# QKV, attention and projection as one pipeline over token slices, with the causal edge added by matmuls

**Profile.** How to read it: one execution, slowest core, us unless ns; L and a number is a source line. 1 busy time by engine, 2 the same in 40 slices (tenths; PEclk the granted TensorE clock), 3 DMA queues, 4 the chain that set the end, 5 groups by cost and what they waited for, 6 DMA issues and landing times.

```text
span 1656.5 us, 22357 instructions; the slowest of 8 cores (1612.4 to 1656.5 us)
## 1 busy us (share of the span) xinstructions
PE 1229.2 (74%) x6890; PEld 676.7 (41%) x6890; DVE 668.9 (40%) x1465; ACT 713.3 (43%) x1101; POOL 421.4 (25%) x448
## 2 busy tenths in 40 slices
PE   7999756776776776356655739888887887887875
PEld 2444322222222222113323427565655655655653
DVE  4111461332133031143455464454645455454635
ACT  2222256666575666311211105454543554454533
POOL 1000011212112111122112002535353533444422
PEclk9999878888798798767767659998999999999987
DMA  9310011011011010493222242105147326526162
GB/s 227 55 32 7 2 36 28 15 36 35 10 33 36 10 33 13 120 309 83 83 90 69 83 153 64 28 27 182 60 165 308 98 78 239 202 89 226 29 208 81
DMA packets 60361, 152.63 MB, mean 92 GB/s; under 512 B 27227, under 2 KB 36812, under 8 KB 55512
## 3 DMA queue, kind: packets, MB, share of 16 engines
q0 software_dynamic: 40800, 104.34, 20.3%
q1 hardware_dynamic: 18438, 34.29, 7.2%
q10 hardware_dynamic: 1010, 12.59, 2.2%
HBM read 213.89 MB, written 65.09 MB: 168 GB/s over the span
## 4 chain that ended last, share of the span: by engine, by line
PE 42%; DVE 17%; ACT 13%; issue 12%; DMA 7%; POOL 4%; another core or an unknown queue 3%; DVEq 1%; ACTq 0%; SPq 0%; POOLq 0%
ACT attAB L683 10%; PE pp L637 8%; PE pp L426 7%; PE pp L480 7%; PE pp L655 5%; DMA xg<-xb_d,ixX 4%; PE pp L518 3%; PE pp L439 3%; POOL attAB L1179 3%; PE pp L461 3%; PE pp L463 3%; DVE yb L1107 2%; DMA ytsl<-ys_d 2%; DVE gub L1134 2%
## 5 line engine op out<-in xcount | busy, mean ns | idle before, releaser
L683 ACT ACTIVATE attAB<-pp,consts_s 128x1024 bf16<-128x1024 f32 (+1 forms) x320 | 303.6, 984 | 199.6 <-PE pp L463 197.6
L637 PE MATMUL pp<-xT,wgu_s 128*128 128x256 bf16 x2944 | 347.9, 278 | 16.1 <-issue 9.5
L637 PEld LDWEIGHTS pp<-xT,wgu_s 128*128 128x128 bf16 x2944 | 290.0, 100 | 65.3 <-issue 23.1
L480 PE MATMUL pp<-attAB,vaug 128*65 128x512 bf16 (+3 forms) x640 | 197.6, 395 | 147.9 <-POOL attAB L1179 86.1
L655 PE MATMUL pp<-wd_s,aT 128*128 128x512 bf16 x736 | 194.6, 413 | 56.7 <-DVE aT L1138 45.7
L790 ACT ACTIVATE sgb<-pp,gsb 128x256 bf16<-128x256 f32 x184 | 88.3, 480 | 310.0 <-PE pp L637 215.4
L1179 POOL TENSOR_TENSOR attAB<-attAB,cmask_s 128x256 bf16<-128x256 bf16 x128 | 92.8, 733 | 479.6 <-ACT attAB L683 477.2
L480 PEld LDWEIGHTS pp<-attAB,vaug 128*65 128x65 bf16 x640 | 54.5, 121 | 278.8 <-issue 277.5
L903 DVE CAST ytst<-pp 65x1024 bf16<-65x1024 f32 x32 | 38.9, 1218 | 311.0 <-PE pp L480 310.5
L1134 DVE TENSOR_SCALAR gub<-gub 128x512 bf16<-128x512 bf16 x184 | 56.8, 309 | 240.5 <-ACT gub L794 222.8
L655 PEld LDWEIGHTS pp<-wd_s,aT 128*128 128x128 bf16 x736 | 70.8, 102 | 171.8 <-issue 115.8
(11 more groups left out here) (169 smaller groups left out, 1352.4 us busy)
## 6 DMA issues: line engine op xcount, KB each, us to landing
xr<-x_n POOLq DMA_DIRECT2D x16, 512.0 KB, 4.6
wgu_s<-wgu ACTq DMA_DIRECT2D x4, 2048.0 KB, 20.0
r_d<-x1f SPq DMA_DIRECT2D x16, 512.0 KB, 3.2
qswp<-qkraw SPq DMA_DIRECT2D x56, 128.0 KB, 2.4
ys_d<-ytst SPq DMA_DIRECT2D x64, 65.0 KB
xsl<-x_t POOLq DMA_DIRECT2D x4, 1024.0 KB, 13.3
wqk<-wqk SPq DMA_DIRECT2D x4, 1024.0 KB, 18.3
ytsl<-ys_d SPq DMA_DIRECT2D x8, 512.0 KB
```

Of the source, the lines that this page charges most:

```text
L480: i = pe.matmul(psy[0:65, h * 512 + o:h * 512 + 512], vaug[:, j * 1056 + (2 * c + h) * 66:j * 1056 + (2 * c + h) * 66 + 65], at[:, h * 512 ...
L637: k = pe.matmul(bank(n % 3)[:, gu * 256:(gu + 1) * 256], w[:, at:at + 128], x[:, c * 256:(c + 1) * 256], start=(c == 0), stop=(c == NCH - 1))
L683: act.activation(attAB[n % 3][:].rearrange("p (b t) -> p b t", t=512)[:, :, 0:w], P[n % 2][:].rearrange("p (b t) -> p b t", t=512)[:, :, 0:w],
```

**Old kernel.**

| what | us |
|---|---|
| median of 3 runs | 1662.35 (1660.59 to 1663.3) |
| the profiled execution, time | 1658.2 |
| its span (slowest core) | 1656.5 |
| TensorE busy | 1229.2 (74%) |
| ScalarE busy | 713.3 (43%) |
| VectorE busy | 668.9 (40%) |
| GpSimd busy | 421.4 (25%) |

**Task.**

```python
qkv = einsum('btc,cd->btd', x, W_attn) + b_attn
q, k, v = split(qkv); q, k = rope(q), rope(k)          # 16 heads of 64
att = where(causal, (q @ k.T) / sqrt(64), -inf)
y = softmax(att) @ v
x = layernorm(x + y @ W_proj + b_proj)
scores = x @ router_w.T + router_b
vals, idx = top_k(scores, 2); cw = softmax(vals)        # per token
out = sum over e of (swiglu(x @ gate_up_w[e].T + gate_up_b[e]) @ down_w[e].T + down_b[e]) * cw[e]
x = layernorm(x + out)
```

**Patch.** Keys are still kept for all tokens, but queries only for one slice of 512. The outer loop is now the query slice Q, the inner one the head pair c. A plan, made when the program is built, lists steps: one per score tile, plus some without a tile ahead and behind. To each step it gives units (work of TensorE that ends in one of two PSUM banks: q/k and v of the next slice, and of the slice before the spreading of the sums, the projection, the transposes, the router, the transposed shares and the bias of the experts) and notes (work of other engines). All engines walk the same list, each in its order. Q, k and v of slice 0 stand ahead of attention, and what follows attention for slice 3 stands behind it. W_attn is streamed in pieces for every slice. The outputs go from SBUF to SBUF, not by DRAM. The matmuls with v stand three steps behind the scores, with four buffers for the exponentials and one PSUM pair for the output. GpSimd's mask is gone: on an edge tile each head's scores get a matmul of the identity with a table of 0 and -1e30 on top. The weights of expert 0 are loaded during slice 3, those of expert 7 after the last tile. The key padding is replaced by two query tiles, each half zero.

```diff
+def _front_plan():
...
+    def front_of(Q, c, at):
+        n = len(at)
+        k, v, q = (3, 1, 2) if n == 4 else (3, n // 2 + 1, n - 2)
+        units[at[k]].append(("qk", Q + 1, 8 + c))
+        units[at[v]].append(("v", Q + 1, c % 4, c // 4))
+        units[at[q]].append(("qk", Q + 1, c))
...
+    def back_of(t, c, at):
+        n = len(at)
+        m = n // 2
...
+        elif c in (2, 3):
+            b = 2 * (c - 2)
+            units[at[1]].append(("pj", t, b, 0))
+            units[at[2]].append(("pj", t, b, 1))
+            units[at[m]].append(("pj", t, b + 1, 0))
+            units[at[m + 2]].append(("pj", t, b + 1, 1))
+            notes[at[n - 1]].append(("norm", t, b))
...
+    for Q in range(4):
+        for c in range(8):
+            at = [step((Q, c, j)) for j in range(4 * Q + 4)]
+            rotations(Q, c, at)
+            if Q < 3:
+                front_of(Q, c, at)
+            if Q > 0:
+                back_of(Q - 1, c, at)
+            if Q == 3 and c == 2:
+                notes[at[0]].append(("weights", 0))
...
+        def scores(t):
...
+            for h in range(2):
+                i = pe.matmul(P[n % 2][:, h * 512:h * 512 + w],
+                              kT[:, c * T + 128 * j:c * T + 128 * j + 128], qz[h][:, o:o + w],
+                              start=True, stop=not edge)
+                if edge:
+                    i = pe.matmul(P[n % 2][:, h * 512:h * 512 + 128], identb[:], nmask[:],
+                                  start=False, stop=True)
+            i.then_inc(S["s_mm"], 1)
...
+        def values(t):
...
+            for h in range(2):
+                if j == 0 and pair > 0:
+                    pe.wait_ge(S["y_ev"], 2 * pair - 1 + h)
+                i = pe.matmul(bank(4 + h)[0:65, o:512],
+                              vaug[:, j * 1056 + (2 * c + h) * 66:j * 1056 + (2 * c + h) * 66 + 65],
+                              at[:, h * 512:h * 512 + w], start=(j == 0), stop=(j == 4 * Q + 3))
...
+        def unit(u):
+            b = unit_bank(u)
+            if unit_no[u] >= 2:
+                v = all_units[unit_no[u] - 2]
+                pe.wait_ge(S[READ[v[0]]], kind_no[v])
...
+        for s in range(len(tile)):
+            if tile[s]:
+                scores(tile[s])
+            for u in units[s]:
+                unit(u)
+            for t in av_at.get(s, ()):
+                values(t)
...
-        for c, Q, j in tiles:
-            if j >= 4 * Q:
-                n = tile_no[(c, Q, j)]
-                pool.wait_ge(S["exp_ok"], n + 1)
-                md = attAB[n % 3][:].rearrange("p (b t) -> p b t", t=512)[:, :, 0:128]
-                pool.tensor_tensor(md, md, cmask[:].unsqueeze(1).broadcast_to((128, 2, 128)),
-                                   ALU.mult).then_inc(S["mask_ok"], 1)
...
+        def put_y(Q, c):
...
+            for h in range(2):
+                sp.dma_start(out=ytsl[64 * h:64 * h + 64, at], in_=y[0:64, hcols(h)]
+                             ).then_inc(S[f"d_y{pair % 2}"], 16)
+                sp.dma_start(out=srow16[8 * h + c:8 * h + c + 1, :], in_=y[64:65, hcols(h)]
+                             ).then_inc(S[f"d_y{pair % 2}"], 16)
```

More of the change, by code:

```diff
@@ L159, in sync, with step, rotations @@
             self.eng.wait_ge(self.sem, self.n)
+def _front_plan():
+    tile, units, notes = [], [], []
+    def step(t=None):
+        tile.append(t)
+        units.append([])
+        notes.append([])
+        return len(tile) - 1
+    def front_of(Q, c, at):
[4 more added lines that the diff above has]
+        units[at[q]].append(("qk", Q + 1, c))
+        if c == 1 and Q < 2:
+            notes[at[3]].append(("x", Q + 2))
+    def rotations(Q, c, at):
+        if c > 0 and Q < 3:
+            q, p = Q + 1, c - 1
+        elif c == 0 and Q > 0:
+            q, p = Q, 7
+        else:
+            return
+        notes[at[1]].append(("rope", q, 8 + p))
+        notes[at[3]].append(("rope", q, p))
+    def back_of(t, c, at):
+        n = len(at)
+        m = n // 2
+        if c == 0:
+            notes[at[0]] += [("xr", t), ("prep", t, 0)]
+            notes[at[2]].append(("prep", t, 1))
+            notes[at[6]].append(("rows", t))
+            notes[at[7]].append(("spread", t))
+        elif c == 1:
+            notes[at[0]].append(("prep", t, 2))
+            notes[at[2]].append(("prep", t, 3))
+            for b in range(8):
+                units[at[2 + b // 2]].append(("bc", t, b))
+        elif c in (2, 3):
[5 more added lines that the diff above has]
+            notes[at[n - 1]].append(("norm", t, b))
+        elif c in (4, 5, 6):
+            b = c - 4
+            units[at[1]].append(("xt", t, b, 0))
+            units[at[2]].append(("xt", t, b, 1))
+            units[at[m]].append(("ro", t, b))
+            if c == 6:
+                units[at[m]].append(("xt", t, 3, 0))
+                units[at[m + 1]].append(("xt", t, 3, 1))
+                units[at[n - 1]].append(("ro", t, 3))
+        else:
+            notes[at[0]].append(("pick", t))
+            notes[at[3]].append(("odds", t))
+            notes[at[4]].append(("share", t))
+            units[at[n - 3]].append(("cw", t))
+            for b in range(4):
+                for h in range(2):
+                    units[at[n - 2 + b // 2]].append(("bi", t, b, h))
+        if c in (3, 4):
+            notes[at[0]].append(("cast", t, 2 * (c - 3)))
+            notes[at[1]].append(("cast", t, 2 * (c - 3) + 1))
+    last = None
+    for c in range(8):
+        a, b, v = step(), step(), step()
+        units[a].append(("qk", 0, 8 + c))
+        units[b].append(("qk", 0, c))
+        units[v].append(("v", 0, c % 4, c // 4))
+        if last is not None:
+            notes[b].append(("rope", 0, 8 + last))
+            notes[v].append(("rope", 0, last))
+        last = c
+        if c == 3:
+            notes[v].append(("x", 1))
+    notes[step()] += [("rope", 0, 15), ("rope", 0, 7)]
+    for Q in range(4):
+        for c in range(8):
+            at = [step((Q, c, j)) for j in range(4 * Q + 4)]
[6 more added lines that the diff above has]
+                notes[at[0]].append(("weights", 0))
+    last_tile = len(tile) - 1
+    for i in range(LAG):
+        a = step()
+        if i == 0:
+            notes[a] += [("xr", 3)] + [("prep", 3, b) for b in range(4)]
+    notes[a].append(("weights", 1))
+    notes[a].append(("rows", 3))
+    notes[step()].append(("spread", 3))
+    for c in range(8):
+        units[step()].append(("bc", 3, c))
+    for b in range(4):
+        for h in range(2):
+            a = step()
+            units[a].append(("pj", 3, b, h))
+        if b % 2 == 1:
+            notes[a].append(("norm", 3, b - 1))
+    for b in range(4):
+        a = step()
+        notes[a].append(("cast", 3, b))
+        units[a].append(("xt", 3, b, 0))
+        units[a].append(("xt", 3, b, 1))
+        if b:
+            units[step()].append(("ro", 3, b - 1))
+    a = step()
+    units[a].append(("ro", 3, 3))
+    notes[a] += [("pick", 3), ("odds", 3), ("share", 3)]
+    return tile, units, notes, last_tile
@@ L229, in build_nc @@
     bvrep = M.at("bvrep_s", [128, D], BF16)
-    qkraw = M.at("qkraw", [128, 16 * T], BF16)
-    vaug = M.at("vaug", [128, 16 * 1056], BF16)
[L232 to L238, removed]
+    wq = [M.at(f"wq{i}", [128, NCH * 128], BF16) for i in range(4)]
+    wv = M.at("wv_s", [128, NCH * 512], BF16)
@@ L297, in build_nc @@
     ixO = M.at("ixO", [128, 2 * NBLK], U32)
-    top = M.off
-    M.off = over
+    assert M.off <= 229368, M.off
+    M.off = low
+    wgu, wds = [], []
+    for s in range(2):
+        wgu.append([M.at(f"wgu{s}{h}_s", [128, GUROW], BF16) for h in range(2)])
+        wds.append(M.at(f"wd{s}_s", [128, NCH * D], BF16))
+    over = M.off
+    ctab = M.at("ctab_s", [128, CT_N], F32)
     ohl = M.at("ohl", [128, 32 * 128], BF16)
@@ L369, in jslice, with tok, hcols, y_at @@
         return tqs, Q * 512 + 512 - tqs
-    tiles = [(c, Q, j) for c in range(8) for Q in range(4) for j in range(4 * Q + 4)]
-    tile_no = {t: i for i, t in enumerate(tiles)}
-    diag_no, n = {}, 0
-    for c, Q, j in tiles:
-        if j >= 4 * Q:
[L377 to L396, removed]
-    order = [q // 2 if q % 2 == 0 else NBLK - 1 - q // 2 for q in range(NBLK)]
+    def tok(b):
+        return slice(b * 128, (b + 1) * 128)
+    def hcols(h):
+        return slice(h * 512, (h + 1) * 512)
+    order = [q // 2 if q % 2 == 0 else NBLK - 1 - q // 2 for q in range(NBLK)]
+    def y_at(t, c):
+        return (8 * t + c) % NYT * 512
+    def x1T_of(t, b):
+        return x1T[b % 2 if t == 3 else 0]
+    starts = [s for s, t in enumerate(tile) if t]
+    av_at = {}
+    for i, t in enumerate(tiles):
+        s = starts[i + LAG] if i + LAG < len(tiles) else last_tile + 1 + i + LAG - len(tiles)
+        av_at.setdefault(s, []).append(t)
+    qk_no, rope_no, n = {}, {}, [0, 0]
+    for us in units:
+        for u in us:
+            if u[0] == "qk":
+                k = u[2] // 8
```

(170 more changed lines are left out.)

813 lines of the change are left out of this document (352 added, 461 removed).

**Forecast.** Only the 996 us front could move, with TensorE bounding steps with extra work and ScalarE the rest: 670 us to attention's end, 110 tail and 660 experts make 1440 us. Predicted 1435 us, 1350 to 1520 for 8 in 10.

**Outcome.** The edit saved 10.0% of the run time.

The changed kernel takes 1501.8 us (median of 4 runs, 1486.8 to 1510.4) against 1662.8 us: a ratio of 0.900, interval 0.893 to 0.907. In some executions the cores of one die show a lower granted clock and the time is longer; medians hold all runs, ratios leave such runs out. The profiled execution took 1499.4 us, its slowest core 1497.8 us.

What follows compares the result with a forecast made beforehand.

Steps and rivals of the forecast that it cites:

- Other stages' work fills attention's gaps: Attention's 320 tiles: QKV of later slices and projection, transposes and router of earlier ones run between tiles, where TensorE waited.
- 2.6 us for a step with a unit: Tile stretch: about 124 steps take 0.86 us of attention matmuls plus 1.73 us of extra work, 322 us together.
- 604 us for the stretch: From the first tile to attention's end: forecast end at 670 us less the 66 us start.
- 14 us for the identity matmuls: Attention's edge tiles: 256 short mask matmuls cost some 14 us, in place of TensorE's wait for GpSimd.
- a wait of 41.9 us: Attention before the change: TensorE's wait for GpSimd's mask, as the prediction read it from the profile.
- a part of 30 us: Tile stretch: two spare PSUM banks, the single output pair and a lower clock in the last slice may add 30 us.
- The start had 66 us: Ahead of attention, slice 0: 20 us of loading and 24 units of QKV, about 66 us.
- its terms 322, 255 and 30: Tile stretch: 124 steps with extra work 322 us, 196 at ScalarE's pace (about 1.3 us) 255, possible hindrances 30.
- the tail 110: After attention: slice 3's sums, projection, norm, router and ranks stay serial, about 110 us.
- the experts 660: Expert stage after the front: not touched by the change, stays at 660 us.
- The way to the other side: Front: in-order queues block one another, TensorE at half rate, unit steps 5.2 us, others 1.7, about 1815 us; slower 0.03.

**Why the prediction was right in its sum and wrong in its reason.**

The prediction said 1435 us in a range of 1350 to 1520; the kernel took 1501.8 us against 1662.8. So the direction and the range held, but the gain was 161 us where 228 were forecast. Its reason held only in part.

**The main cause.** In attention the kernel before left TensorE waiting: of 476 us it was busy for 331 at a granted clock of 0.84, and it waited 82.8 us for GpSimd's mask and 52.1 us for exponentials. ScalarE in turn waited 173.9 us for scores. These waits, and the lower clock that went with them, are what the change takes away. It does so in three ways at once, and each was run alone in the kernel before. Attention's order alone (values, the matmuls with v, three tiles behind the scores and without a stop, instead of two behind and with a stop at the end of every query slice of a head pair) gave 1508.6 us. Overlap of the stages alone gave 1533.8 us. The matmul mask alone gave 1573.9 us. Any two together, and all three, gave 1498.7 to 1504.8 us. The parts do not add up, because they remove the same waits. With the order alone attention, read from 200 us on, went from 476 to 329 us: TensorE's waits fell by 95 us (143.4 to 48.2), its busy time by 54 us (331 to 277, with the clock at 0.98), and ScalarE's wait for scores fell to 41.9 us, so that the exponentials, 286 us busy in 329, became the limit.

**"Other stages' work fills attention's gaps."** This was the step that carried the gain in the prediction, and it is not the needed one. Overlap is enough for most of the gain (ratio 0.922 by itself), but on top of the new order and mask it is worth nothing that can be measured: a ratio of 0.900 (1501.8 us) with it, 0.904 (1504.8 us) without. The prediction never priced the order, though a reader of the diff could see it: a mask of 0.73 us on GpSimd between exponential and values, values two tiles behind, and the next scores queued behind those values on the in-order TensorE. That this did not spoil the time is luck: overlap and the matmul mask, which it did price, come to 1502.1 us without the new order, while overlap alone lies outside the range.

**Why overlap brings so little more.** After the order alone is changed, attention has few gaps left to fill: TensorE is idle for some 54 of its 336 us. Overlap moves about 131 us of QKV (three of four slices of the 175 us, 20 to 195, that it took, with TensorE busy nearly throughout) and 205 us of projection, norm and router (the part behind attention falls from 322 us to 117) out of stretches of their own, and with them some 235 us of TensorE's work into the stretch from the first tile to the last (busy 518 us instead of 282). So that stretch grows by 286 us, from 336 to 622, against 103 us gained at the start (195 to 92) and 205 us at the tail: 22 us ahead of the experts, 853 to 831. Neither engine is full in the 622 us: TensorE is idle for 104 us, and ScalarE waits 168 us for scores. The prediction had a limit for this in its model (2.6 us for a step with a unit, that is eight matmuls of another stage, 1.73 us, between two tiles), and its 604 us for the stretch were near the 622. But the model's price is not what the stretch goes by: with seven of eight such matmuls of q, k, v and the projection left out, up to 96 steps should have gone at 1.3 instead of 2.6 us, some 125 us less in all; the stretch got shorter by 68 us, and ScalarE still waited 147 us for scores. So that 604 came so near to 622 is in part luck. What holds the scores up instead is left open. The traces show waits of TensorE for VectorE to empty the single PSUM pair of the output (29.7 us, and 56.3 with those matmuls left out), and in the first slice, 91 to 196 us, a chain that runs for 36% through SyncE's issuing of transfers; neither was changed by itself.

**The mask.** The prediction counted some 14 us for the identity matmuls, in place of a wait of 41.9 us. Its row held the full-width matmuls alone; over all shapes the page before has 86.1 us:

```profile
L480 PE MATMUL pp<-attAB,vaug 128*65 128x512 bf16 (+3 forms) x640 | 197.6, 395 | 147.9 <-POOL attAB L1179 86.1
```

In the kernel before the mask alone was worth 89 us (1662.8 to 1573.9). TensorE's waits in attention fell by only some 43 us, as part of the wait for GpSimd became a wait for the exponential; the other 41 us are matmuls that took less time, at a granted clock of 0.98 instead of 0.84. In the pipeline the mask was worth nothing with the new order (1498.7 us with GpSimd's mask, 1501.8 without) and 32 us with the old one (1533.8 and 1502.1). The values of one edit differ by the slack that the rest of the kernel leaves.

**The clock.** The prediction allowed for a clock below full only as a part of 30 us. In the attention before, with 88 waits for the mask of up to 2.4 us and 102 for an exponential of up to 1.2 us, the mean granted clock was 0.84, a mix of the levels 1.2 and 2.4 GHz; with the order changed alone, 0.98. The Trainium skill, page "TensorE: Matmul & The Clock Gate", section "A second HAM failure mode: psum-queue depth-cycling", tells of a kernel that loses throughput because frequent short idles between groups of matmuls make the clock switch to and fro. This trace agrees in part: 0.84 with the waits for the mask, 0.98 without most of them. But with the mask alone moved, and 256 matmuls added by that, TensorE still had 161 waits for the exponential, of up to 1.4 us and 88.4 us together, and the clock was 0.98 as well. So short waits as such did not go with the low clock here; which property of them does is not shown.

**The sizes.** The sum was 1440 us; the profiled core's span was 1497.8. The start had 66 us (20 us of loading and 24 units of 1.73 us, which add up to 61.5) and took 92; the stretch of tiles had 604 (670 less 66; its terms 322, 255 and 30 add up to 607) and took 622; the tail 110 and took 117; the experts 660 and took 667. That makes 26 + 18 + 7 + 7 = 58 us. Nearly half of it is the start, where the trace has VectorE's fill of the v tile, 14.15 us, and SyncE's queue in the chain. Taking both away brought the first expert matmul forward by some 20 us, but no shorter total could be shown.

**The way to the other side.** In-order queues that block one another, with TensorE at half rate and 1815 us, did not come: the granted clock in the stretch is 0.92. ScalarE does wait 168 of the 622 us for scores, but no longer than the 174 us in attention before.

**What to carry to other kernels.**

When a long pipeline replaces staged code, list every order and buffer depth that it changes on the way and run each alone: here a loop of five lines that puts the values three tiles behind the scores, with one buffer more, gave 1508.6 us, and the whole pipeline 1501.8. Gains that remove the same wait don't add, so price a part by what is left with the others in place, not by the wait that the old profile shows. And before moving work into gaps, count the gaps that a cheaper edit leaves: here TensorE was idle for 54 us in attention once the order was changed, and some 235 us of its work were to go there.

**What was not expected of the hardware.**

- TensorE's matmuls in attention ran at a mean clock of 0.84 with 135 us of waits, none over 2.4 us for the mask or 1.2 us for the exponential, and at 0.98 with 88.4 us of waits for the exponential of up to 1.4 us. So the waits cost more than their own length: with the order changed alone, 95 us fewer waits went with 54 us less time for the same matmuls.
- GpSimd's mask took 0.85 us each instead of 0.73 in the kernel with the order changed alone, and TensorE waited 14.2 us for it instead of 82.8: a slower mask cost less, as the values were due later.
- The expert stage, whose code none of these edits touched, took 613 to 666 us by core in the profiled execution of the changed kernel, and one die's cores were the longer ones (644 to 666 against 613 to 628). In the kernel before it took 614 to 661 us. Differences of 20 us in the front are hard to see in the total of the slowest core.
